# Pass 2 of a graph and attention layer: q by pairs of 64x64 products on two row halves, and the tile loop written out

## The chip, the cores and the metric

The kernel runs on one core of a Trainium2 chip. The core has five engines with instruction streams of their own: TensorE (PE; its weight loads are listed apart as PEld), VectorE (DVE), ScalarE (ACT), GpSimd (POOL) and SyncE (SP), which here only starts DMA transfers. They wait for each other through semaphores. The metric is the device time of one execution in microseconds (us), the median of several runs.

## The reference

For 10,000 rows of 1024 numbers the layer computes a graph convolution, a linear attention and a small gated feed-forward network. Cut to what matters here:

```python
xn = _layernorm(x, axis=-1)
x = x + gnn(xn, edge_index, W, b) + mix(xn[None], Wq, Wk, Wv, Wo)[0]
x = x + ffn(_layernorm(x, axis=-1)[None], ...)[0]

# mix: 16 heads of 64 columns
q = einsum('bhsd,hde->bhse', x, Wq)          # a 64x64 matrix for each head
phi_q = elu(q) + 1.0
kv = einsum('bhsd,bhse->bhde', phi_k, v);  k_sum = sum(phi_k, axis=2)
z = einsum('bhsd,bhd->bhs', phi_q, k_sum)
ctx = einsum('bhsd,bhde->bhse', phi_q, kv) / (z[..., None] + EPS)
return combined @ Wo
```

## The kernel before, in words

A tile is 128 rows; there are 79 (NT), the last with 16 rows. After a preparation, pass 1 walks all tiles, gathers k and v into 64x64 matrices for each head and adds the edges of the graph. A middle part folds these matrices and Wo into one matrix M of 1024x1024. Pass 2, which this change touches, walks the tiles again and makes the output.

For accuracy each f32 operand of a large product stands as two f16 parts, high and low, and a product is made three times: high x high, high x low, low x high. In pass 2 TensorE makes for each tile t:

- mix(t, 0) to mix(t, 7) (lines 942 to 961): y @ W + a @ M, in two halves of 512 output columns, each in four quarters of 12 products. y is the tile with the graph sum, a is phi_q divided by z. Quarters 0 and 1 of a half take y, 2 and 3 take a. The halves go to PSUM banks 4 and 5.
- q for tile t+1 (lines 973 to 984), between mix parts 0 and 1. Wq is held block diagonal: chunk c is 128x128 and has heads 2c and 2c+1 as two 64x64 blocks with zeros beside them. The eight chunks take 24 products of 128 rows and 128 columns (lines 964 to 966). Chunks 0 to 3 go to bank 2 and 4 to 7 to bank 3, and q_done counts up after each bank.
- two transposes and one more product for tile t-2 (lines 991, 993) between mix parts 2 and 3; they need sh3 and hw of VectorE.
- the feed-forward products for tile t-2 (lines 1002 to 1008, again lines 964 to 966, now with hwT) between mix parts 4 and 5. They wait for hwT_hi and sh3T of ScalarE (h_hi) and hwT_lo of VectorE (h_lo).
- the gate products for tile t-1 (lines 1013 to 1016) between mix parts 5 and 6.

The program is written by hand: each engine runs its own `step(t)` in a fixed order, and semaphores with counts tie the engines. When mix(t-1, 7) is done, VectorE reads its half (L1303 to L1309, `mixed(p, 1)`), takes mean and variance (L1369 to L1372), GpSimd makes the reciprocal root (L596, L598), ScalarE normalises (L731, L735) and makes exp(min(q, 0)) - 1 in two halves of three instructions (L742, L744, L746). VectorE meanwhile does the gate arithmetic (`gate_out`, to L1358), then phi = max(q, that) in two halves (L1382), multiplies with the sums of k (L1388, operand ksb), adds by head (L1391), takes the reciprocal (L1394, L1396), and then writes hwT_lo (L1399). After it come the first half of the next output (L1303 again) and the low parts of the three staged operands (L1293, `low`). GpSimd divides phi by z (L602); ScalarE writes a's high part (L764), VectorE its low part (L1293 with wvreg), and SyncE starts a DMA transpose of both, which gives aT.

Pass 2 runs through `walk2`: five steps written out, a hardware loop of 25 turns with three steps each (L381), and the rest written out. In the loop, counts of semaphores and tile numbers come from registers, so engines carry register instructions there. SyncE's part was written out already.

Of the kernel before, what the change touches and what calls it, by code (L numbers as in the profile page):

```python
# [5 lines left out]
ALU = mybir.AluOpType  # L6
# [69 lines left out]
def gps_layer(nc, x, src, dst, gnn_W, gnn_b, Wq, Wk, Wv, Wo, w_in, w_out, w1, w2, wg, we, gb, eb, out):  # L76
# [23 lines left out]

    P2_FIRST = 3
    P2_TURNS = (NTF - 2 - P2_FIRST) // RING

# [12 lines left out]
    with ExitStack() as ctx:  # L116
# [261 lines left out]
        def walk2(eng, step):  # L378
            for t in range(-2, P2_FIRST):
                step(Tile(t))  # L380
            with eng.Fori(0, P2_TURNS) as i:  # L381
                for u in range(RING):
                    step(Tile(P2_FIRST + u, i))
            for t in range(P2_FIRST + RING * P2_TURNS, NT + 2):
                step(Tile(t))
# [19 lines left out]
        def _(sp):  # L405
# [71 lines left out]
            def step(t):  # L477
# [13 lines left out]
                if n.within(NT):  # L491
                    wait(sp, mix_done, count_of(o, 2, 2))
                    sp.wait_ge(a_lo, count_of(n, 1, 1))
                    turn(aT[n.slot], as_, aT_loaded[n.slot])
# [114 lines left out]
        def _(act):  # L609
# [96 lines left out]
            for h in range(2):  # L706
                act.activation(ksb[:, h * HALF:(h + 1) * HALF], bank(h), ACT.Copy).then_inc(mid_act, 1)
# [18 lines left out]
            def step(t):  # L726
# [9 lines left out]
                if n.within(NT):  # L736
                    wait(act, a_lo, count_of(t, 1, 1))
# [23 lines left out]
                if n.within(NT):  # L761
                    act.wait_ge(a_ready, count_of(n, 1, 1))
                    wait(act, aT_loaded[t.slot], t.turn * 16 + 16)
                    act.activation(as_[:, 0, :], phi[:, :], ACT.Copy, scale=s_a).then_inc(a_hi, 1)  # L764
# [8 lines left out]
        def _(pe):  # L773
# [194 lines left out]
            def step(t):  # L968
# [4 lines left out]
                if prep:  # L973
                    if t.base == -1:
                        pe.wait_ge(wq_split, 2)
                        pe.wait_ge(m_lo_done, 2 * C)
                    pe.wait_ge(xT_loaded, count_of(n, 16, 16))
                    for h in range(2):
                        wait(pe, elu_ready, count_of(t, 2, h + 1))
                        for c in range(CH):  # L980
                            cc = h * CH + c
                            mm = thrice(wide(2 + h, P, c), xT[:, cc, :], xT[:, C + cc, :], wq_hi[:, cc, :],
                                        wq_lo[:, cc, :], True, True)
                        mm.then_inc(q_done, 1)
# [40 lines left out]
        def _(dve):  # L1025
# [334 lines left out]
            def step(t):  # L1360
# [49 lines left out]
                if prep:  # L1410
                    low(n, a_hi, a_lo, as_, phi[:, :], s_a)
# [35 lines left out]
```

## Time and profile before

| | us |
|---|---|
| median of 3 runs | 2777.2 (2776.17 to 2778.91) |
| the profiled execution | 2776.5 |
| its span | 2774.8 |
| PE busy | 2648.6 (95%) |
| PE weight loads | 1643.6 (59%) |
| DVE busy | 2272.6 (82%) |
| ACT busy | 1273.3 (46%) |
| POOL busy | 382.7 (14%) |

The span is the profiled execution from its first to its last instruction; 1.7 us lie around it. Matmul records overlap, since each lasts longer than the distance to the next: the pace of TensorE is read from the starts of neighbouring records. A line such as L964 is a line of the kernel; lines 964 to 966 stand in a helper and serve three uses, told apart by their operands (xT for q, hwT for the feed-forward products, nT for the gate). Pass 2 takes the span from about 573 us to its end.

### The profile page before, as it was taken

How to read it: one execution, taken by the hardware profiler on the slowest of the kernel's cores; microseconds unless marked ns; L12 is line 12 of the kernel's file. 1: busy time of each engine (PE TensorE's matmuls, PEld its weight loads, DVE VectorE, ACT ScalarE, POOL GpSimd, SP SyncE). 2: the span in 40 equal slices, each digit the busy share in tenths (PEclk: the TensorE clock that was granted, in tenths of full speed). 3: DMA queues.
4: the chain of work that ended last, by engine and by line, in shares of the span. 5: the costliest groups of instructions: out<-in, count | busy, mean ns of one | idle time of the engine just before them, and what ended most of it. 6: DMA issues, size and time to landing. Idle time of an engine off the chain costs nothing.

```text
span 2774.8 us, 49611 instructions
## 1 busy us (share of the span) xinstructions
PE 2648.6 (95%) x16454; PEld 1643.6 (59%) x16454; DVE 2272.6 (82%) x5164; ACT 1273.3 (46%) x1821; POOL 382.7 (14%) x595
## 2 busy tenths in 40 slices
PE   5899999869999999999999999999999999999997
PEld 4788888735555555555555555555555555555554
DVE  6678888768888888888888888888888888888884
ACT  1688888644344343434344343434343443434341
POOL 2134333101010101101010101101010101011010
PEclk9899999889999999999999999999999999999998
DMA  9985556445656555565656565555656555555641
GB/s 294 362 290 153 153 157 158 139 92 121 152 122 146 127 142 132 132 143 121 151 117 147 125 146 128 139 136 128 145 120 151 121 145 128 143 131 134 143 95 47
DMA packets 736557, 406.15 MB, mean 146 GB/s; under 512 B 678702, under 2 KB 678702, under 8 KB 736376
## 3 DMA queue, kind: packets, MB, share of 16 engines
q1 hardware_dynamic: 720072, 342.59, 51.0%
q10 hardware_dynamic: 10672, 41.94, 3.8%
q0 software_dynamic: 5760, 20.97, 3.3%
q8 instruction: 26, 0.43, 0.1%
q14 instruction: 27, 0.22, 0.0%
HBM read 146.38 MB, written 93.39 MB: 86 GB/s over the span
## 4 chain that ended last, share of the span: by engine, by line
PE 82%; DVE 8%; issue 3%; DMA 3%; ACT 2%; POOL 1%; DVEq 0%; ACTq 0%; SPq 0%; POOLq 0%
PE ps L955 19%; PE ps L957 19%; PE ps L958 19%; PE ps L964 5%; PE ps L965 5%; PE ps L966 5%; DMA agg_rows<-xn,e_idx 2%; PE ps L876 2%; DVE stats L1119 1%; PE ps L1007 1%; PE ps L892 1%; PE ps L991 1%; ACT mreg L649 1%; DVE mreg L1179 1%; PE ps L993 1%
## 5 line engine op out<-in xcount | busy, mean ns | idle before, releaser
L955 PE MATMUL ps<-w_hi,zreg 128*128 128x512 f16 x1264 | 480.7, 380 | 0.0
L957 PE MATMUL ps<-w_lo,zreg 128*128 128x512 f16 x1264 | 479.5, 379 | 0.0
L958 PE MATMUL ps<-w_hi,zreg 128*128 128x512 f16 x1264 | 479.3, 379 | 0.0
L957 PE MATMUL ps<-mreg,zreg 128*128 128x512 f16 x1264 | 479.1, 379 | 0.0
L958 PE MATMUL ps<-mreg,zreg 128*128 128x512 f16 x1264 | 479.1, 379 | 0.0
L955 PE MATMUL ps<-mreg,zreg 128*128 128x512 f16 x1264 | 479.0, 379 | 0.0
L760 ACT ACTIVATE greg<-greg,sc 128x1024 f16<-128x1024 f32 x79 | 90.7, 1148 | 429.6 <-DVE greg L1407 429.6
L602 POOL TENSOR_TENSOR phi<-phi,z 128x1024 f32<-128x1024 f32 x79 | 151.2, 1915 | 858.9 <-DVE z L1396 858.9
L731 ACT ACTIVATE xn<-zreg,mv 128x1024 f32<-128x1024 f32 x79 | 98.0, 1241 | 363.9 <-POOL mv L598 363.9
L767 ACT ACTIVATE exb<-exb 128x73 f32<-128x73 f32 x79 | 21.0, 265 | 467.4 <-DVE exb L1324 467.4
L955 PEld LDWEIGHTS ps<-w_hi,zreg 128*128 128x128 f16 x1264 | 123.8, 98 | 151.4 <-issue 20.9
L958 PEld LDWEIGHTS ps<-w_hi,zreg 128*128 128x128 f16 x1264 | 123.8, 98 | 149.6 <-issue 0.8
L958 PEld LDWEIGHTS ps<-mreg,zreg 128*128 128x128 f16 x1264 | 123.7, 98 | 149.2
L957 PEld LDWEIGHTS ps<-mreg,zreg 128*128 128x128 f16 x1264 | 123.6, 98 | 131.7
L957 PEld LDWEIGHTS ps<-w_lo,zreg 128*128 128x128 f16 x1264 | 124.0, 98 | 130.9 <-issue 0.3
L955 PEld LDWEIGHTS ps<-mreg,zreg 128*128 128x128 f16 x1264 | 123.5, 98 | 130.9
L596 POOL TENSOR_TENSOR mv<-mv,mhalf 128x1 f32<-128x1 f32 x79 | 42.7, 540 | 1143.3 <-DVE mv L1372 1143.3
L1303 DVE SCALAR_TENSOR_TENSOR zreg<-ps,sc,xreg 128x512 f32<-128x512 f32 x158 | 117.7, 745 | 89.9 <-PE ps L958 89.9
L1306 DVE SCALAR_TENSOR_TENSOR zreg<-wkb,rowsum,zreg 128x512 f32<-128x512 f32 x158 | 173.9, 1101 | 15.4
L1293 DVE SCALAR_TENSOR_TENSOR wvreg<-phi,sc,wvreg 128x1024 f16<-128x1024 f32 x79 | 101.4, 1284 | 86.4 <-ACT wvreg L764 86.3
L892 PE MATMUL ps<-wkb,phi 128*128 128x128 f32 x1264 | 157.6, 278 | 13.9 <-DVE mreg L1179 12.4
L876 PEld LDWEIGHTS ps<-mreg 128*128 128x128 f32 (+1 forms) x1264 | 150.5, 191 | 21.0 <-issue 18.7
(269 smaller groups left out, 5805.8 us busy)
## 6 DMA issues: line engine op xcount, KB each, us to landing
xreg<-in_x_dram SPq DMA_DIRECT2D x156, 512.0 KB, 3.6
greg<-agg_rows SPq DMA_DIRECT2D x78, 512.0 KB, 4.3
out_dram<-zreg SPq DMA_DIRECT2D x78, 512.0 KB, 3.3
agg_rows<-zreg ACTq DMA_DIRECT2D x10, 2048.0 KB, 14.7
agg_rows<-zreg ACTq DMA_DIRECT2D x16, 1024.0 KB, 5.0
zreg<-in_L_gnn_W_dram SPq DMA_DIRECT2D x1, 4096.0 KB, 15.1
agg_rows<-zreg ACTq DMA_DIRECT2D x1, 4096.0 KB, 13.6
zreg<-in_L_mix_Wo_dram SPq DMA_DIRECT2D x2, 1536.0 KB, 9.4
```

The lines of the kernel that those rows point to most:

```text
L602: pool.tensor_tensor(p3, p3, z16[:, :, None].to_broadcast([P, H, DH]), ALU.mult)\
L876: mm = pe.matmul(bank(4 + c // 3)[:, (c % 3) * (P + 1):(c % 3 + 1) * (P + 1)], phi1[t.slot][0:rows, c * P:(c + 1) * P], xn1[t.slot][0:rows ...
L892: mm = pe.matmul(wide(2 + h, P, c), x1T[:, h * CH + c, :], wkbd[:, h * CH + c, :], start=True, stop=True)
L955: pe.matmul(bank(4 + h), lhs[:, c, :], u_hi[:, c, cols], start=(quarter == 0 and c == 0), stop=False)
L957: pe.matmul(bank(4 + h), lhs[:, c, :], u_lo[:, c, cols], start=False, stop=False)
L958: mm = pe.matmul(bank(4 + h), lhs[:, C + c, :], u_hi[:, c, cols], start=False, stop=(quarter == 3 and c == C - 1))
L964: pe.matmul(o, l_hi, r_hi, start=start, stop=False)
L965: pe.matmul(o, l_hi, r_lo, start=False, stop=False)
L966: return pe.matmul(o, l_lo, r_hi, start=False, stop=stop)
L1293: dve.scalar_tensor_tensor(staged[:, 1, :], full, scale, staged[:, 0, :], ALU.mult, ALU.subtract)\
L1303: dve.scalar_tensor_tensor(x_, bank(4 + h), t_inv, xin[t.slot][:, cols], ALU.mult, ALU.add)\
L1306: dve.scalar_tensor_tensor(x_, bias_b[:, cols], rowsum[:, bass.ds(t.n, 1)], x_, ALU.mult, ALU.add)\
```

## The change

TensorE's q. Each chunk's block-diagonal product becomes two products: head 2c with partitions 0 to 63 of xT and of Wq, head 2c+1 with partitions 64 to 127. Each has 64 rows, the same 128 columns of weights (the rows of the tile) and 64 moving columns. The pair is issued one behind the other, for each of the three high and low combinations, and the two write to different banks: bank 2 gets the even heads, bank 3 the odd ones. q_done now counts up twice at the end of q, and TensorE waits for both halves of elu_ready before q.

Order of heads. phi, ksb and z16 now hold the even heads first and then the odd ones. The old order is made again where a is staged: ScalarE writes its high part through a permuted view, and VectorE's low part is made by two instructions, one for each parity, so a_lo counts up by two for each tile.

Loop. walk2 writes all 81 steps out. The diff:

```diff
-    P2_FIRST = 3
-    P2_TURNS = (NTF - 2 - P2_FIRST) // RING
...
         def walk2(eng, step):
-            for t in range(-2, P2_FIRST):
-                step(Tile(t))
-            with eng.Fori(0, P2_TURNS) as i:
-                for u in range(RING):
-                    step(Tile(P2_FIRST + u, i))
-            for t in range(P2_FIRST + RING * P2_TURNS, NT + 2):
+            for t in range(-2, NT + 2):
                 step(Tile(t))
...
                     wait(sp, mix_done, count_of(o, 2, 2))
-                    sp.wait_ge(a_lo, count_of(n, 1, 1))
+                    sp.wait_ge(a_lo, count_of(n, 2, 2))
...
             for h in range(2):
-                act.activation(ksb[:, h * HALF:(h + 1) * HALF], bank(h), ACT.Copy).then_inc(mid_act, 1)
+                act.activation(ksb[:, :].rearrange("p (i c d) -> p c i d", i=2, c=C)[:, h * CH:(h + 1) * CH],
+                               bank(h).rearrange("p (c i d) -> p c i d", i=2, d=DH), ACT.Copy).then_inc(mid_act, 1)
...
                 if n.within(NT):
-                    wait(act, a_lo, count_of(t, 1, 1))
+                    wait(act, a_lo, count_of(t, 2, 2))
...
                     wait(act, aT_loaded[t.slot], t.turn * 16 + 16)
-                    act.activation(as_[:, 0, :], phi[:, :], ACT.Copy, scale=s_a).then_inc(a_hi, 1)
+                    act.activation(as_[:, 0, :].rearrange("p (c i d) -> p i c d", i=2, d=DH),
+                                   phi[:, :].rearrange("p (i c d) -> p i c d", i=2, d=DH), ACT.Copy, scale=s_a)\
+                        .then_inc(a_hi, 1)
...
                     pe.wait_ge(xT_loaded, count_of(n, 16, 16))
-                    for h in range(2):
-                        wait(pe, elu_ready, count_of(t, 2, h + 1))
-                        for c in range(CH):
-                            cc = h * CH + c
-                            mm = thrice(wide(2 + h, P, c), xT[:, cc, :], xT[:, C + cc, :], wq_hi[:, cc, :],
-                                        wq_lo[:, cc, :], True, True)
-                        mm.then_inc(q_done, 1)
+                    wait(pe, elu_ready, count_of(t, 2, 2))
+                    for c in range(C):
+                        for k in range(3):
+                            for i in range(2):
+                                rows = slice(i * DH, (i + 1) * DH)
+                                x_, w_ = xT[rows, c + (C if k == 2 else 0), :], (wq_lo if k == 1 else wq_hi)
+                                mm = pe.matmul(wide(2 + i, DH, c), x_, w_[rows, c, rows],
+                                               start=(k == 0), stop=(k == 2))
+                                if k == 2 and c == C - 1:
+                                    mm.then_inc(q_done, 1)
...
                 if prep:
-                    low(n, a_hi, a_lo, as_, phi[:, :], s_a)
+                    dve.wait_ge(a_hi, count_of(n, 1, 1))
+                    hi, lo = [as_[:, k, :].rearrange("p (c i d) -> p i c d", i=2, d=DH) for k in range(2)]
+                    for i in range(2):
+                        dve.scalar_tensor_tensor(lo[:, i], phi[:, i * HALF:(i + 1) * HALF].rearrange(
+                            "p (c d) -> p c d", d=DH), s_a, hi[:, i], ALU.mult, ALU.subtract).then_inc(a_lo, 1)
```

TensorE before, in a written-out step of the tail, at q; L958 ends a quarter of mix, lines 964 to 966 with xT are q:

```order
L958 MATMUL ps<-w_hi,zreg 128x512
L964 MATMUL ps<-wq_hi,xT 128x128 [waits elu_ready,xT_loaded]
L965 MATMUL ps<-wq_lo,xT 128x128
L966 MATMUL ps<-wq_hi,xT 128x128
L964 MATMUL ps<-wq_hi,xT 128x128
```

TensorE after, at the same place (line 979 is q, line 953 ends the quarter):

```order
L953 MATMUL ps<-w_hi,zreg 128x512
L979 MATMUL ps<-wq_hi,xT 128x64 [waits elu_ready,xT_loaded]
L979 MATMUL ps<-wq_hi,xT 128x64
L979 MATMUL ps<-wq_lo,xT 128x64 x2
L979 MATMUL ps<-wq_hi,xT 128x64 x4
L979 MATMUL ps<-wq_lo,xT 128x64 x2
```

Each product of 128 moving columns has become two of 64, and the wait for elu_ready in the middle of q is gone.

VectorE before, in the loop, from phi to the operand of the feed-forward products (hwT_lo):

```order
L1293 SCALAR_TENSOR_TENSOR ns<-xn,ns 128x1024 [waits n_hi,gate_chain]
L1381 ISA
L1382 SCALAR_TENSOR_TENSOR phi<-ps,sc,phi 128x512 [waits qexp_done]
L1381 REGISTER_ALU
L1382 SCALAR_TENSOR_TENSOR phi<-ps,sc,phi 128x512 [waits qexp_done]
L1388 SCALAR_TENSOR_TENSOR phi<-phi,ksb 128x1024 [waits elu_ready]
L1390 REGISTER_ALU
L1391 TENSOR_REDUCE z<-phi 128x16 [waits z_chain]
L1393 REGISTER_ALU
L1394 TENSOR_SCALAR z<-z 128x16 [waits z_chain]
L1395 REGISTER_ALU
L1396 RECIPROCAL z<-z 128x16 [waits z_chain]
```

VectorE after, in a middle step, from the product with ksb (now L1386) past hwT_lo (now L1397) to the low part of a, which is staged in wvreg (L1412):

```order
L1386 SCALAR_TENSOR_TENSOR phi<-phi,ksb 128x1024 [waits elu_ready]
L1389 TENSOR_REDUCE z<-phi 128x16 [waits z_chain]
L1392 TENSOR_SCALAR z<-z 128x16 [waits z_chain]
L1394 RECIPROCAL z<-z 128x16 [waits z_chain]
L1397 TENSOR_TENSOR hwT_lo<-ps,hwT_hi 128x256 [waits h_hi]
L1301 SCALAR_TENSOR_TENSOR zreg<-ps,sc,xreg 128x512 [waits stored0,mix_done]
L1304 SCALAR_TENSOR_TENSOR zreg<-wkb,rowsum,zreg 128x512 [waits mix_read]
L1307 BN_STATS stats<-zreg 128x6 [waits xp_ready]
L1405 SCALAR_TENSOR_TENSOR greg<-xn,dis,greg 128x1024 [waits g_loaded,xn_ready]
L1291 SCALAR_TENSOR_TENSOR greg<-xn,greg 128x1024 [waits x_hi]
L1412 SCALAR_TENSOR_TENSOR wvreg<-phi,sc,wvreg 128x8x64 [waits a_hi]
L1412 SCALAR_TENSOR_TENSOR wvreg<-phi,sc,wvreg 128x8x64
```

The register instructions are gone, and the low part of a takes two instructions.

## Rows read from the trace of the kernel before

**Rows 1.** Windows view: us; busy us of PE, PEld, DVE, ACT, POOL; PEclk, DMA, GB/s.

```profile
700.00:2600.00 1900.00, 1900.00 (x11321) 1060.50 (x11319) 1622.20 (x3559) 772.53 (x1049) 184.54 (x210) 1.00 0.57 135
```

**Rows 2.** Timeline of TensorE, a steady tile: start, length, engine, line, operands, idle before.

```profile
1518.92 0.22 PE L964 MATMUL ps<-wq_hi,xT 128*128 128x128 f16 x1
...
1520.26 0.38 PE L955 MATMUL ps<-w_hi,zreg 128*128 128x512 f16 x1
...
1522.85 0.38 PE L955 MATMUL ps<-mreg,zreg 128*128 128x512 f16 x1
...
1546.10 0.22 PE L964 MATMUL ps<-wq_hi,xT 128*128 128x128 f16 x1
```

**Rows 3.** Timeline of all engines, one tile of the written-out tail.

```profile
2658.70 0.38 PE L958 MATMUL ps<-mreg,zreg 128*128 128x512 f16 x1
...
2659.18 0.75 DVE L1303 SCALAR_TENSOR_TENSOR zreg<-ps,sc,xreg 128x512 f32<-128x512 f32 x1 [1.19 <-PE ps L958]
...
2662.68 0.19 POOL L598 TENSOR_TENSOR mv<-mv 128x1 f32<-128x1 f32 x1
...
2665.15 0.67 ACT L742 ACTIVATE phi<-ps,sc 128x512 f32<-128x512 f32 x1
...
2666.61 0.18 DVE L1358 CAST sh<-hs 128x32 fp32r<-128x32 f32 x1
...
2667.81 0.14 PEld L991 LDWEIGHTS ps<-ident,hw 128*128 128x128 f32 x1
...
2669.07 0.75 DVE L1382 SCALAR_TENSOR_TENSOR phi<-ps,sc,phi 128x512 f32<-128x512 f32 x1 [0.36 <-ACT phi L746]
...
2672.75 0.36 DVE L1399 TENSOR_TENSOR hwT_lo<-ps,hwT_hi 128x256 fp32r<-128x256 f32 x1
...
2673.43 0.19 PEld L964 LDWEIGHTS ps<-w_hi,hwT_hi 128*128 128x128 f32 x1
...
2673.88 0.39 PE L965 MATMUL ps<-w_lo,hwT_hi 128*128 128x512 f32 x1
```

**Rows 4.** Timeline, the third tile of a turn of the loop.

```profile
1325.55 0.38 PE L958 MATMUL ps<-mreg,zreg 128*128 128x512 f16 x1
...
1339.84 0.37 DVE L1399 TENSOR_TENSOR hwT_lo<-ps,hwT_hi 128x256 fp32r<-128x256 f32 x1
...
1340.44 0.19 PEld L964 LDWEIGHTS ps<-w_hi,hwT_hi 128*128 128x128 f32 x1 [0.28 <-issue]
...
1340.78 0.39 PE L965 MATMUL ps<-w_lo,hwT_hi 128*128 128x512 f32 x1
```

**Rows 5.** Waits from 700 to 2600 us: who waited: us, times, longest.

```profile
PEld ps L964 <- issue: 6.3, 23, 0.3
```

**Rows 6.** Timeline of TensorE in the preparation, and chain of waits in pass 1.

```profile
84.05 0.27 PE L840 MATMUL ps<-ident,xn 128*128 128x128 f32 x1
84.25 0.39 PE L841 MATMUL ps<-ident,xn 10*128 10x10 f32 x2
...
142.58 0.87 PE ps L870 x8
```

**Rows 7.** Timeline, next tile of the tail; instruction fetches of the page.

```profile
2685.90 0.38 PE L958 MATMUL ps<-mreg,zreg 128*128 128x512 f16 x1
...
q8 instruction: 26, 0.43, 0.1%
```

**Rows 8.** VectorE's groups, 700 to 2600 us: count, busy, mean ns, idle before.

```profile
L1306 DVE SCALAR_TENSOR_TENSOR zreg<-wkb,rowsum,zreg 128x512 f32<-128x512 f32 x140 | 154.6, 1104 | 14.4
L1382 DVE SCALAR_TENSOR_TENSOR phi<-ps,sc,phi 128x512 f32<-128x512 f32 x140 | 104.7, 748 | 28.8 <-ACT phi L746 28.8
...
L1293 DVE SCALAR_TENSOR_TENSOR wvreg<-phi,sc,wvreg 128x1024 f16<-128x1024 f32 x70 | 89.9, 1284 | 78.4 <-ACT wvreg L764 78.4
```

**Rows 9.** ScalarE's groups over the whole span.

```profile
L658 ACT ACTIVATE mreg<-xreg,mv_slot 128x1024 f32<-128x1024 f32 x79 | 98.1, 1242 | 53.1 <-PE ps L876 49.0 <-POOL mv_slot L542 3.8
...
L718 ACT ACTIVATE xn<-xreg,mvt 128x1024 f32<-128x1024 f32 x79 | 97.5, 1234 | 1.8 <-DMA xreg<-in_x_dram 1.8
```

## The prediction

> **What bounds the kernel now.** I read the page first, then pass 2 alone. The windowed view shows TensorE busy for all of the 1900 us from 700 to 2600, at a granted clock of 1.00, with VectorE at 1622 us, 85% [rows 1]. So the period of a tile is, at first sight, TensorE's own stream. Its timeline gives that period: the q products of two neighbouring tiles start at 1518.92 and 1546.10, 27.18 us apart. Within it the 24 products of q take 1518.92 to 1520.26, 1.34 us or 55.8 ns each, and twelve products of 512 columns take 1520.26 to 1522.85, 215.8 ns each [rows 2]. So 384 columns more cost 160 ns, 0.417 ns each, and a product of 64 columns would stream in 55.8 - 26.7 = 29.1 ns.
>
> "TensorE always busy" is not yet "TensorE alone sets the time": a saving on it counts only until some wait of its own ends last. So I looked for the wait with the least slack. It is the one in front of the feed-forward products (L964 on hwT), which needs hwT_lo from VectorE (L1399). VectorE gets there along a fixed path that starts where TensorE ends a tile (last L958): L1303, the rsqrt on GpSimd (L598), normalisation and phi on ScalarE (L731 to L746), the z chain, L1399. In a tile of the written-out tail the last L958 starts at 2658.70, L1303 at 2659.18, L598 at 2662.68, ScalarE's L742 at 2665.15, VectorE's second L1382 at 2669.07 after 0.36 of waiting for ScalarE, and L1399 ends at 2672.75 + 0.36 = 2673.11, 14.41 us after the start of that L958. TensorE loads the weights for L964 at 2673.43 and starts L965 at 2673.88, 15.18 us after it [rows 3]. That is 0.32 us between the operand and the load, and part of it is the way of the signal. How much, the third tile of each turn of the loop tells: there L1399 ends at 1339.84 + 0.37 = 1340.21, the load starts at 1340.44, late by a stall, and L965 follows at 1340.78, 15.23 us after its L958 [rows 4]. So an operand that comes last costs 0.23 to 0.24 us to the load and 0.34 from there to L965. The waits show that load as late 23 times in 70 tiles, once in each turn of three [rows 5]. The real slack is therefore 0.32 - 0.24 = 0.08 us in the tail and less in the loop, where ScalarE and VectorE carry register instructions. Two rings of almost the same length stand beside each other: TensorE's stream (27.2 us), and TensorE's second half-tile behind the long chain.
>
> **The change, part by part.** (a) q. 24 products of 128 rows and 128 columns become 48 of 64 rows and 64 columns, in pairs on the two row halves, each with its own weight load. No row of before shows two products side by side. Bounds: beside each other, a pair costs one stream, 24 x 29.1 ns = 0.70 us; one behind the other, 48 x 29.1 = 1.40 us; if loads or issue allow no product faster than today's q products, 48 x 55.8 = 2.68 us. I take 0.70: the trace shows that a weight load runs under the product before it, and that a 128-column f16 product with its load fits in 55.8 ns. The two ends are the nearest rows I have, so 1.40 and 2.68 stay as cases.
>
> (b) Entering and leaving the half-array form, twice a tile. The nearest rows are the products on 10 rows in the preparation: the 128-row transpose L840 starts at 84.05 and the 10-row product behind it at 84.25, 0.20 us later, where transposes follow each other in 0.87 / 8 = 0.109 [rows 6]. So one crossing costs 0.09; two are 0.18, the lower bound 0. The Trainium skill ("TensorEngine Tiling (Array Packing)", Key Properties) says that changing the tiling mode drains TensorE; by that the 0.09 is real and is paid again on the way out, and the trace agrees as far as one direction goes. Against this change speaks also its "Performance Considerations": about 60 cycles of overhead for each product, so that a small free dimension gains nothing; 64 columns stand just above that, and a pair would then gain only by running beside its partner.
>
> q therefore costs 0.70 + 0.18 = 0.88 instead of 1.34 and frees 0.46 us of TensorE.
>
> (c) What of it reaches the end. With q shorter by 0.46, TensorE would load L964 at 14.73 - 0.46 = 14.27 us, but hwT_lo allows it at 14.41 + 0.24 = 14.65 and L965 at 14.65 + 0.34 = 14.99. Nothing in the chain from the last L958 to L1399 starts from q: ScalarE's L742 starts at 6.45 us, behind its own normalisation, while q was done at about 4 (2.8 for the last product and the first quarter, 1.34 for q). So the period falls by 15.18 - 14.99 = 0.19 us and no more; the other 0.27 becomes a stall of TensorE at L964. A shorter q than this gains nothing further.
>
> (d) The loop written out. The tail, already written out, runs from L958 at 2658.70 to L958 at 2685.90 in 27.20 us [rows 3, 7], the period of the loop, so the branch costs TensorE nothing by itself. What goes is the late third tile, 15.23 against 15.18, at 25 turns 1.2 us. The chain also takes its tail length everywhere, which is what (c) used. TensorE's instructions then have to be fetched all the way; the page shows 26 fetches in 0.1% of the DMA time [rows 7], and the tail, which has to be fetched as well, ran at the same period. I cost it at nothing; its cover is the stream itself, where most products take 216 ns each, and a fetch that came late would be a visible gap in it.
>
> (e) VectorE's low half of a in two instructions of 512 instead of one of 1024: 2 x 0.748 - 1.284 = +0.21 us by L1382, at most 2 x 1.104 - 1.284 = +0.92 by L1306 [rows 8]. It lies behind L1399 and before the next L1303, where VectorE now idles 1.19 us for TensorE [rows 3]. The period takes 0.19 of that, so 1.00 is left over 0.21 to 0.92: hidden. ScalarE's high half writes by heads; a 1024 write with a permuted row (L658) costs 1.242 against 1.234 plain (L718) [rows 9]: nothing. The transpose of a starts some 0.2 us later; its readers come in the second quarter of the next tile.
>
> (f) q_done comes for both halves at the end of q, and elu_ready is waited for in full at its start. VectorE's second L1382, the last reader of banks 2 and 3, starts at 2669.07, some 19 us ahead of the next q; ScalarE reads q 2 us after it is done. Nothing. sh3 (L1358), ready at 2666.61 + 0.18, is needed by the load of L991 at 2667.81, 1.02 us later [rows 3]; less 0.24 for the signal and 0.46 for the earlier arrival, 0.3 us are left.
>
> **Sum.** About 75 tiles of the 79 are in steady state: 75 x 0.19 = 14.3 us, and 1.2 for the third tiles: 15.5. From the profiled execution (2776.5, span 2774.8; the median of the runs is 2777.2, 0.7 above) that is 2761.0.
>
> **Rivals.**
> 1. No pairing (the slower side). Both halves share what issues or loads them, and the 48 products come one behind the other: 1.40 + 0.18 = 1.58 against 1.34, +0.24 us in each of 79 tiles, 19 us, less 1.2 for the loop: 2794. It decides from a pair time of 48 ns on ((1.34 - 0.18) / 24); above that each ns costs 1.9 us in all. For it: no row shows two products at once, and each half brings its own load. Against: loads already hide. With products no faster than today's, q is 2.68: +1.52 a tile, 2895.
> 2. Half pairing. A pair takes 41 to 49 ns, q frees -0.02 to 0.17, and the time lies between 2763 and 2777, about 2772.
> 3. No cap. If the chain to L1399 were to shrink with q, all 0.46 would count: 75 x 0.46 + 1 = 35 us, 2741. Against it: the third tiles show the stall already with nothing saved.
> The Trainium skill ("TensorE: Matmul & The Clock Gate", the table "Why this matters for your kernels") says that small-K products on distinct row groups run concurrently, starting 4 ns apart or less. By that the pair costs about one stream, which is the 0.70 of (a); nothing in this trace shows it.
>
> **How the numbers follow.** Forecast (paired, capped) 0.50; half pairing 0.14; no pairing 0.26; far slower 0.06; no cap 0.04. A change under about 0.2%, 5.5 us, can't be told from none here. Faster: 0.50 + 0.04 + a quarter of half pairing, 0.57; within 0.2%: 0.11; slower: 0.32. The predicted time is 2761. The forecast's own range is 2757 to 2766 (slack of 0.02 us either way, the number of steady tiles); to leave out no more than 2 in 10 the range has to reach the serial case: 2755 to 2797.
>
> **What would show it.** Right: q takes about 0.9 us from its first product to the next 512-column product, pairs start within a few ns of each other; the period is 27.0; TensorE idles about 0.25 us ahead of L964 in every tile, and the waits name hwT_lo (L1399 of before) or the issue there; VectorE's idle before L1303 falls from 1.2 to about 0.8. Wrong in (a): starts spaced 29 ns or more one by one. Wrong in (b): gaps before the first q product or the product after the last. Wrong in (c): a period below 26.9. Wrong in (e): VectorE without idle before L1303.

## The result, and the profile after

The changed kernel takes 2751.6 us (median of 4 runs, 2749.5 to 2752.6), against 2776.9 for the kernel before. The ratio is 0.9903, with a 95% interval of 0.9891 to 0.9915: 25 us faster, 1%. The forecast was 15.5 us, the range 2755 to 2797; the time lies below it. The profiled execution took 2751.2 us with a span of 2748.8.

The windowed view of the kernel after, 700 to 2600 us, in the columns of [rows 1], reads:

```profile
700.00:2600.00 1900.00, 1900.00 (x13180) 1023.89 (x13178) 1661.57 (x3680) 783.75 (x1065) 187.19 (x213) 1.00 0.61 138
```

It looks like [rows 1]: TensorE busy all the time, granted clock 1.00. A busy share of 100% doesn't tell where a tile's time went; the instructions done in the same 1900 us do: ScalarE, whose work per tile is unchanged, has 1065 against 1049, one tile of some 15 more.

The timeline of TensorE at q in a steady tile of after (a group of rows with xN holds N products; L979 is q, L950, L952 and L953 are L955, L957 and L958 of before):

```profile
1615.05 0.38 PE L953 MATMUL ps<-w_hi,zreg 128*128 128x512 f16 x1
1615.36 0.20 PE L979 MATMUL ps<-wq_hi,xT 64*128 64x64 f16 x2
1615.40 0.19 PE L979 MATMUL ps<-wq_lo,xT 64*128 64x64 f16 x2
...
1616.04 0.19 PE L979 MATMUL ps<-wq_hi,xT 64*128 64x64 f16 x2
1616.16 0.39 PE L950 MATMUL ps<-w_hi,zreg 128*128 128x512 f16 x1
```

Here the two products of a pair start 3 to 4 ns apart and pairs follow each other every 29.1 ns. q takes 1615.36 to 1616.16, 0.807 us in finer time, instead of 1.340 [rows 2]. From the last 512-column product to the first q product 0.312 us pass instead of 0.216 [rows 2], and from the last pair to the next 512-column product 0.126, where another pair would have followed after 0.029: by these two distances a crossing costs 0.096 us on the way in and 0.097 on the way out. In each direction one more distance is 0.010 longer than the others of its kind: from the first pair to the second, and from the first to the second 512-column product behind q (0.226 instead of 0.216). A whole crossing is therefore 0.107 us, and q frees 1.340 - 0.807 - 0.096 - 0.010 = 0.43 us of TensorE a tile.

The timeline of all engines at the feed-forward products of the same tile (its last mix product L953 starts at 1612.45; L1397 makes hwT_lo and is L1399 of before; L959 and L960 are L964 and L965):

```profile
1612.45 0.38 PE L953 MATMUL ps<-mreg,zreg 128*128 128x512 f16 x1
...
1612.93 0.75 DVE L1301 SCALAR_TENSOR_TENSOR zreg<-ps,sc,xreg 128x512 f32<-128x512 f32 x1 [0.65 <-PE ps L953]
```

```profile
1626.51 0.36 DVE L1397 TENSOR_TENSOR hwT_lo<-ps,hwT_hi 128x256 fp32r<-128x256 f32 x1
...
1626.94 0.19 PEld L959 LDWEIGHTS ps<-w_hi,hwT_hi 128*128 128x128 f32 x1 [0.30 <-issue]
...
1627.28 0.39 PE L960 MATMUL ps<-w_lo,hwT_hi 128*128 128x512 f32 x1
...
1639.28 0.38 PE L953 MATMUL ps<-mreg,zreg 128*128 128x512 f16 x1
```

Three things matter here. L1397 ends at 1626.51 + 0.36 = 1626.87, 14.41 us after L953 started, as before [rows 3]. The load for L959 starts at 1626.94, only 0.07 us after it. And the period is 1639.28 - 1612.45 = 26.83 us, where before had 27.19 to 27.20. The waits of the same stretch show that load held up in every tile, not in one of three as in [rows 5], and VectorE's wait for the last mix product at 0.64 us a time (45.6 / 71):

```profile
DVE zreg L1301 <- PE ps L953: 45.6, 71, 0.7
PEld ps L979 <- issue: 30.1, 71, 0.4
PEld ps L959 <- issue: 21.5, 71, 0.3
```

### The profile page after: what moved, and what is told of

It is laid out like the page before. It is cut to its first block, busy times and chain, and to the rows that moved or that the text cites. A ratio compares the mean times of both kernels' runs of the same rounds, so it can differ in the third digit from the quotient of the medians.

```text
span 2748.8 us, 49206 instructions
## 1 busy us (share of the span) xinstructions
PE 2621.1 (95%) x18350; PEld 1585.4 (58%) x18350; DVE 2291.4 (83%) x5243; ACT 1273.0 (46%) x1821; POOL 382.5 (14%) x595
## 4 chain that ended last, share of the span: by engine, by line
PE 82%; DVE 8%; DMA 3%; issue 3%; ACT 2%; POOL 1%; DVEq 0%; ACTq 0%; SPq 0%; POOLq 0%
PE ps L950 20%; PE ps L953 19%; PE ps L952 19%; PE ps L959 4%; PE ps L960 4%; PE ps L961 4%; DMA agg_rows<-xn,e_idx 2%; PE ps L979 2%; PE ps L871 2%; DVE stats L1117 1%; PE ps L1005 1%; PE ps L887 1%; DVE mreg L1177 1%; PE ps L989 1%; PE ps L991 1%
## 5 line engine op out<-in xcount | busy, mean ns | idle before, releaser
L950 PE MATMUL ps<-w_hi,zreg 128*128 128x512 f16 x1264 | 482.5, 382 | 1.2 <-DMA zreg<-greg 1.2
L952 PE MATMUL ps<-w_lo,zreg 128*128 128x512 f16 x1264 | 480.6, 380 | 0.0
L953 PE MATMUL ps<-w_hi,zreg 128*128 128x512 f16 x1264 | 480.6, 380 | 0.0
L952 PE MATMUL ps<-mreg,zreg 128*128 128x512 f16 x1264 | 479.1, 379 | 0.0
L953 PE MATMUL ps<-mreg,zreg 128*128 128x512 f16 x1264 | 479.1, 379 | 0.0
L950 PE MATMUL ps<-mreg,zreg 128*128 128x512 f16 x1264 | 479.0, 379 | 0.0
L950 PEld LDWEIGHTS ps<-w_hi,zreg 128*128 128x128 f16 x1264 | 123.6, 98 | 157.3 <-issue 21.7
L953 PEld LDWEIGHTS ps<-w_hi,zreg 128*128 128x128 f16 x1264 | 124.0, 98 | 150.4 <-issue 1.9
L953 PEld LDWEIGHTS ps<-mreg,zreg 128*128 128x128 f16 x1264 | 123.6, 98 | 149.2
L952 PEld LDWEIGHTS ps<-w_lo,zreg 128*128 128x128 f16 x1264 | 124.1, 98 | 131.6 <-issue 1.4
L952 PEld LDWEIGHTS ps<-mreg,zreg 128*128 128x128 f16 x1264 | 123.6, 98 | 131.8
L950 PEld LDWEIGHTS ps<-mreg,zreg 128*128 128x128 f16 x1264 | 123.5, 98 | 130.9
L1304 DVE SCALAR_TENSOR_TENSOR zreg<-wkb,rowsum,zreg 128x512 f32<-128x512 f32 x158 | 181.5, 1149 | 5.6
L1412 DVE SCALAR_TENSOR_TENSOR wvreg<-phi,sc,wvreg 128x512 f16<-128x512 f32 x158 | 111.7, 748 | 86.4 <-ACT wvreg L757 86.3
```

What stands on the lines that cost most here:

```text
L950: pe.matmul(bank(4 + h), lhs[:, c, :], u_hi[:, c, cols], start=(quarter == 0 and c == 0), stop=False)
L952: pe.matmul(bank(4 + h), lhs[:, c, :], u_lo[:, c, cols], start=False, stop=False)
L953: mm = pe.matmul(bank(4 + h), lhs[:, C + c, :], u_hi[:, c, cols], start=False, stop=(quarter == 3 and c == C - 1))
L1304: dve.scalar_tensor_tensor(x_, bias_b[:, cols], rowsum[:, bass.ds(t.n, 1)], x_, ALU.mult, ALU.add)\
L1412: dve.scalar_tensor_tensor(lo[:, i], phi[:, i * HALF:(i + 1) * HALF].rearrange("p (c d) -> p c d", d=DH), s_a, hi[:, i], ALU.mult, ALU.sub ...
```

## The experiments

Ratios are of each kernel to the kernel before, measured side by side with it on the same chip. All periods are counted from last mix product to last mix product in the steady part. The loop of the kernel before has 24 turns (tiles 3 to 74, by P2_TURNS and by the 24 branches in VectorE's trace of pass 2), not 25.

**1. The loop written out, alone** (q stays 24 products).

```
-            for t in range(-2, P2_FIRST):
-                step(Tile(t))
-            with eng.Fori(0, P2_TURNS) as i:
-                for u in range(RING):
-                    step(Tile(P2_FIRST + u, i))
-            for t in range(P2_FIRST + RING * P2_TURNS, NT + 2):
+            for t in range(-2, NT + 2):
                 step(Tile(t))
```

> The kernel before with the loop of pass 2 written out and nothing else; q stays 24 products of 128 columns. Theory (TensorE's own stream sets the period before): only the late load in the first step of each turn goes, 27.208 to 27.193 us a tile over 75 tiles, about 1.1 us, so 2775 to 2776. Rival (the chain over VectorE was the bound before and the written-out loop shortens it by 0.08 to 0.2 us a tile): 6 to 15 us less, 2762 to 2771. Rival (fetching the written-out code costs): slower than before.

Measured: 2778.9 us beside 2778.2 of the kernel before, ratio 1.0000 (0.9991 to 1.0010). The late tiles are gone: 27.193 us in every tile, and the 74 tiles from 3 to 77 take 2012.30 us instead of 2013.36, 1.05 us less. The medians can't show so little. In the profiled execution nothing is left of it at the end, because the part behind tile 77 takes 62.93 us instead of 61.69. The timelines of TensorE at the feed-forward products of tile 77, of the kernel before and then of this one, show why:

```profile
2753.80 0.39 PE L964 MATMUL ps<-w_hi,hwT_hi 128*128 128x512 f32 x1
2754.03 0.39 PE L965 MATMUL ps<-w_lo,hwT_hi 128*128 128x512 f32 x1
2754.26 0.40 PE L966 MATMUL ps<-w_hi,hwT_lo 128*128 128x512 f32 x1
```

```profile
2752.20 0.63 PE L961 MATMUL ps<-w_hi,hwT_lo 128*128 128x512 f32 x1
2752.62 0.63 PE L959 MATMUL ps<-w_hi,hwT_hi 128*128 128x512 f32 x1
2753.05 0.63 PE L960 MATMUL ps<-w_lo,hwT_hi 128*128 128x512 f32 x1
```

The same products follow each other in 0.23 us before and in 0.43 us here. In both kernels TensorE falls to the lower of its two clock levels, 1.2 instead of 2.4 GHz, after the idle time of the emptying pipeline; in the kernel before the higher level is back almost 2 us sooner. The windows of the tail, in the columns of [rows 1], show it in the granted clock, 0.87 in the kernel before (first row) and 0.81 here:

```profile
2725.00:2750.00 25.00, 16.10 (x89) 9.50 (x88) 13.46 (x41) 3.10 (x5) 0.74 (x2) 0.87 0.12 33
```

```profile
2725.00:2750.00 25.00, 16.09 (x86) 9.93 (x85) 12.21 (x39) 3.11 (x5) 0.73 (x2) 0.81 0.12 34
```

The kernel after has this longer end too, 62.97 us. But writing out the loop doesn't bring it by itself. In run 8, whose loop is written out as well, the end takes 61.08 us, and its window is below; in shift_16 of run 5, which keeps the loop, it takes 63.13.

```profile
2725.00:2750.00 25.00, 16.33 (x91) 9.38 (x89) 13.81 (x41) 3.10 (x5) 0.74 (x2) 0.86 0.14 37
```

Over all kernels here the end takes 61.1 to 63.2 us, with the loop or without it. What does go with the written-out loop is the time outside the span: 2.5 to 2.7 us in every execution here, against 1.7 to 1.8 in the kernel before.

**2. The pairs, with the loop kept** (the changed kernel with the loop of before put back).

> The changed kernel with the loop of pass 2 kept as it was; q in pairs of 64x64. Theory (the wait for hwT_lo is the next limit, and its price is 0.24 us in the one step of a turn where it stands in separate register instructions and 0.07 elsewhere): periods of about 27.24, 26.86 and 26.92 us in the three steps of a turn, mean 27.0, about 15 us less than before, 2761 to 2762, and TensorE's load for the feed-forward products 0.24, 0.07 and 0.07 us behind the end of hwT_lo. Rival (the loop has no part in it): as the changed kernel, period 26.83, 2752.

Measured: 2901.0 us, ratio 1.0441 (1.0424 to 1.0459), where 2761 was expected. This was the surprise of the study. Two tiles of a turn have periods of 26.9 us and the third about 33. VectorE's timeline at the end of a turn, its wait in the waits from 700 to 2600 us, and the instruction fetches of the page (L1309 is L1303 of before; the last mix product started at 755.11):

```profile
760.25 0.75 DVE L1309 SCALAR_TENSOR_TENSOR zreg<-ps,sc,xreg 128x512 f32<-128x512 f32 x1 [5.36 <-issue]
...
DVE zreg L1309 <- issue: 116.7, 22, 5.4
...
q14 instruction: 142, 1.16, 0.2%
q8 instruction: 28, 0.46, 0.1%
```

VectorE starts 5.1 us after the product instead of 0.42 to 0.51, and "issue" says that it waited for nothing that the profile shows. The trace holds the branch at the turn's end and then nothing on VectorE for 4.6 us. The queue q14 fetches five pieces of 8 KB in every turn (1.16 MB / 142 = 8.2 KB each), where before it fetched 27 in all, one in about 290 us. TensorE's queue q8 hardly changes, although TensorE's body is the one that grew most. VectorE executes 292 instructions in a turn, register instructions included, where before has 289: the low part of a is two instructions in each of three tiles. At this point three explanations stood open: the pairs on TensorE, the length of VectorE's body, its place in the code.

**3. The same without the two instructions for a's low part** (one instruction, unpermuted; it leaves out the change of order, so the output is wrong and only the time counts).

> The kernel with the pairs and the loop of pass 2 kept (2901.0 us), but VectorE's low part of a written by one unpermuted instruction instead of two, so that VectorE's program is that of the kernel before; the low part then stands in another order of channels than the high part, so the output is not the reference's. Theory (VectorE's loop body has grown by three instructions, and with them it no longer runs on without fetching code): the 4.6 us stall at the end of each turn of the loop goes, the period is that of the pairs with 0.165 us more for TensorE's wait in one tile of three, 26.9 us, and the time is 2753 to 2760 us. Rival (TensorE's longer loop body, or the order of the halves, is what costs): the time stays near 2900 us.

Measured: 2762.3 us, ratio 0.9939 (0.9922 to 0.9955); the stall is gone and q14 has 27 fetches. So the pairs on TensorE are not the cause. The mean period is 27.01 us; I had expected 26.9 and 2753 to 2760 us, and the difference is taken up with run 6.

**4. The kernel before with a's low part in two instructions**, everywhere, and then only outside the loop.

```
-                    low(n, a_hi, a_lo, as_, phi[:, :], s_a)
+                    for i in range(2):
+                        cols = slice(i * HALF, (i + 1) * HALF)
+                        dve.scalar_tensor_tensor(as_[:, 1, cols], phi[:, cols], s_a, as_[:, 0, cols],
+                                                 ALU.mult, ALU.subtract).then_inc(a_lo, 1)
```

> The kernel before with one edit: the low part of a is written by two instructions of VectorE of 512 columns each instead of one of 1024; q stays 24 products, the loop stays. Theory (it is the size of VectorE's loop body): the stall of 4.6 to 5 us per turn of the loop appears here too, 24 turns, 2778 + 24 x 5 = about 2895 us. Rival (the stall belongs to the pairs on TensorE): 2777 to 2780 us, no change, since VectorE has 0.9 us of idle time per tile for the 0.2 us.

> The kernel before with the low part of a split in two instructions only in the steps ahead of the loop and behind it; inside the loop it is one. VectorE's loop body is as long as before, but begins four instructions later. Theory (the size of the body decides): no change, 2777 us, and the stall only with the body split. Rival (the place at which the body begins or ends in the code decides): the stall of about 5 us per turn, about 2895 us.

Measured: 2897.6 us, ratio 1.0424 (1.0405 to 1.0443), and 2892.6 us, ratio 1.0410 (1.0393 to 1.0428). So q need not be touched: an edit on VectorE of 0.2 us per tile, hidden in its idle time, costs 120 us. The second run seemed to say that place alone decides. The trace shows otherwise: inside the loop I had let the single instruction raise its semaphore by two, and VectorE's turn shows 15 EVENT_SEMAPHORE records instead of 12. Each increment by two comes with an instruction of its own, so this body has 292 instructions as well and lies where that of the first run lies. The run tells nothing on place.

**5. Place alone.** The kernel before, with n memsets of one element more in VectorE's setup, long before pass 2, for n = 4, 16 and 48; and experiment 2 with n = 40.

```
+            for k in range(n):
+                dve.memset(pad[:, k:k + 1], 0.0).then_inc(consts_dve, 1)
```

> The kernel before, pass 2 and its loop untouched; four memsets of one element each on VectorE are added in the setup at the start of the kernel, so that all later code of VectorE stands four instructions further on. Theory (where the loop's body stands among the 8 KB pieces in which code is fetched decides): about 5 fetches in each turn of the loop and a stall of 4.6 to 5 us in each of the 24 turns, 2778 + 24 x 4.7 = 2885 to 2900 us. Rival (the stall came with what was changed in or around the loop): 2777 to 2780 us.

> The kernel before, pass 2 and its loop untouched, with 16 one-element memsets more on VectorE in the setup. Theory (pieces of 128 instructions; the loop's body, 289 instructions, is held as long as it lies in three pieces and is fetched anew in every turn when it lies in four; from the runs so far its last instruction stands 5 to 10 instructions ahead of a piece's end in the kernel before): 16 more push its end over the edge while its start is still short of one, so about 5 fetches and 4.6 to 5 us per turn, 2880 to 2900 us. Rival (only the length of the body decides, and 289 instructions are held wherever they stand): 2777 to 2781 us.

> As the run with 16 memsets more, with 48. Theory: the start of the body has passed the next edge too, it lies in three pieces again, no stall, 2777 to 2782 us. Rival (code of VectorE that ends further on, or a longer program, is what costs): as slow as with 16 or slower.

> The kernel with the pairs and the loop of pass 2 kept, which took 2901.0 us, with 40 one-element memsets more on VectorE in the setup. Its loop body is the same, three instructions longer than that of the kernel before, and stands 40 further on. Theory (128 instructions of 64 bytes are one 8 KB piece; the body of some 280 fits in three pieces from most starts and lies across four from a few, and 40 takes it past the edge): the stall goes altogether and the time is that of the run with VectorE's program unchanged, 2760 to 2764 us, although more instructions are executed. Rival (the longer body is what costs): the time stays near 2900 us.

| run | body starts, ends later than in before by | body | time, us | ratio (95%) |
|---|---|---|---|---|
| shift_4 | 4, 4 | 289 | 2779.8 | 1.0001 (0.9991 to 1.0010) |
| low split outside | 4, 7 | 292 | 2892.6 | 1.0410 (1.0393 to 1.0428) |
| shift_16 | 16, 16 | 289 | 2866.0 | 1.0309 (1.0288 to 1.0329) |
| pairs_in_loop_shift_40 | 44, 47 | 292 | 2761.8 | 0.9936 (0.9919 to 0.9952) |
| shift_48 | 48, 48 | 289 | 2777.8 | 0.9995 (0.9985 to 1.0005) |

Positions are in VectorE's executed instructions, up to the first turn; low_split_before and pairs_in_loop lie at 4, 7 too. Shift_4 missed its expectation, which counted run 4's second kernel as a body of 289; shift_16 and shift_48, forecast after that, came out on the side of place, though shift_16 with 87 us for the 102 to 122 of its theory. Sixteen memsets that cost nothing themselves make the kernel 87 us slower, and 48 do not. The waits of shift_16 from 700 to 2600 us, and its instruction fetches:

```profile
DVE zreg L1306 <- issue: 95.6, 22, 4.4
...
q14 instruction: 142, 1.16, 0.1%
```

The picture that fits all of them: in the kernel after, q14 shows a series of fetches that lie 128 of VectorE's instructions apart on the mean (34 steps over 4347 instructions, with other fetches of the same queue between them), so a piece of 8 KB holds 128. A body of 289 lies in three pieces or, from some starts, in four. If its last instruction stands 4 to 6 short of a piece's edge in the kernel before, then 4 more keep it in three, 7 and 16 push it into four, and 44 or 48 bring its start past an edge, in three again. (The expectation of shift_16 has 5 to 10, from a count taken one turn too late.) The traces bear the edge out. Counted from the start of the kernel, the first turn ends with VectorE's instruction 2267 in the kernel before and 2271 in shift_4, which run freely, and with 2274 and 2283 in the kernels that stall; pairs_in_loop_shift_40 and shift_48, whose bodies begin at 2023 and 2027 and go on past that point, fetch a piece there, at 2276 and 2273. In four pieces, five are fetched anew in each turn. The place is shown by the runs; that the limit is a number of pieces held at once is my reading, and how VectorE keeps them was not tested apart. The Trainium skill ("Runtime: NRT & Kernel Launch", Instruction fetch mechanics) says that a taken branch to a target outside the held window waits for a fetch, and that kernels prefer full unrolling for it; the stall at the branch agrees, with 4.6 us. The same section of the Trainium skill gives 16 KiB for a block; q14 shows 8.2 KB a fetch.

**6. What the loop costs the pairs when nothing stalls.** pairs_in_loop_shift_40 does the same work as the kernel after and takes 10 us more. Its periods are 26.87, 26.92 and 27.24 us, on the mean 27.01 against 26.83; the expectation of run 2 had 26.86, 26.92 and 27.24. Its timeline in the first step of a turn (the one that [rows 4] calls the third tile) and in the second (L1408 makes hwT_lo, L968 is L964 of before):

```profile
1741.54 0.37 DVE L1408 TENSOR_TENSOR hwT_lo<-ps,hwT_hi 128x256 fp32r<-128x256 f32 x1
...
1742.14 0.19 PEld L968 LDWEIGHTS ps<-w_hi,hwT_hi 128*128 128x128 f32 x1 [0.70 <-issue]
...
1768.57 0.36 DVE L1408 TENSOR_TENSOR hwT_lo<-ps,hwT_hi 128x256 fp32r<-128x256 f32 x1
...
1769.00 0.19 PEld L968 LDWEIGHTS ps<-w_hi,hwT_hi 128*128 128x128 f32 x1 [0.33 <-issue]
```

From the operand's end to the load: 1742.14 - 1741.91 = 0.23 us in the one, 1769.00 - 1768.93 = 0.07 in the other. In finer time 0.236 and 0.071. The order of TensorE's instructions says what the first has more. Here are the same places of the kernel before, first step of a turn and second:

```order
1029 L958 MATMUL ps<-w_hi,zreg 128x512
1030 L999 ISA
1031 L73 ISA [waits h_lo,h_hi]
1032 L964 MATMUL ps<-w_hi,hwT_hi 128x512 [waits out_ready]
...
1363 L958 MATMUL ps<-w_hi,zreg 128x512
1364 L964 MATMUL ps<-w_hi,hwT_hi 128x512 [waits out_ready,h_lo,h_hi]
```

At the first step of a turn a count to wait for is worked out in a register (L73), and that instruction stands behind the wait for h_lo. The trace has both in the sequencer ahead of the weight load (PEldq): hwT_lo ends at 1741.906, a semaphore instruction (L1007) runs from 1741.946 for 0.051 us, the register instruction from 1742.051 for 0.042, and the load starts at 1742.142.

```profile
L1007 PEldq EVENT_SEMAPHORE  x1: 51/51/51, 1741.9 to 1741.9; - x1
L73 PEldq FUSED_REGOPS  x1: 42/42/42, 1742.1 to 1742.1; - x1
```

In the other step, as in written-out code, a single semaphore instruction holds the wait. It ends at 1768.976, 0.047 us behind hwT_lo, and the load follows 0.025 later. The 0.165 us are this, and [rows 4] of the kernel before is such a step.

This is less than a third of what the loop costs here, 0.53 us a turn. Most of the rest is the chain on the other engines: from the last mix product to the end of hwT_lo pass 14.65, 14.44 and 14.49 us in the three steps, and 14.41 to 14.42 in every tile of the kernel after. That makes 0.33 us a turn.

**7. hwT_lo made earlier.** The changed kernel, with the block of L1397 moved on VectorE right behind the two operations that read q's banks, ahead of the z chain.

```
+                if last:
+                    dve.wait_ge(h_hi, count_of(o, 2, 2))
+                    dve.tensor_tensor(hwT_lo[...], ps[:, 0, 0:2 * P], hwT_hi[...], ALU.subtract).then_inc(h_lo, 1)
+                if prep:
                     if t.base == -1:
...
                     dve.reciprocal(z16[:, :], z16[:, :]).then_inc(z_chain, 1)
-                if last:
-                    (the same block)
```

> The changed kernel with hwT_lo made on VectorE right behind the second half of phi, ahead of the product with ksb and the sums by head, instead of behind them; nothing is left out. Theory (TensorE is held by hwT_lo for 0.076 us a tile in the changed kernel and by nothing else): the period falls from 26.833 to 26.756 us, 5.8 us in all, 2745 to 2746, and the load for the feed-forward products starts with the product before it. Rival (another wait is late next: sh3 at L991, or VectorE's own ring): period stays at 26.80 to 26.83, 2750 to 2752.

> The same kernel as the version with the low part of the gated weights made earlier, run again beside the others of this call: 2741 to 2748 us, period 26.793 us, by either theory.

Measured: 2743.5 us, ratio 0.9872 (0.9855 to 0.9888); measured again 2748.4 us, ratio 0.9885 (0.9868 to 0.9901). By its interval this version beats the kernel before. Both medians are below that of the changed kernel too, by 3 to 8 us, but the second interval overlaps that kernel's 0.9891 to 0.9915; what is firm is the period. The period is 26.793 us in every tile, 0.04 below the kernel after. The load for L959 now starts with its predecessor's product:

```profile
1705.51 0.38 PE L953 MATMUL ps<-w_hi,zreg 128*128 128x512 f16 x1
1705.51 0.19 PEld L959 LDWEIGHTS ps<-w_hi,hwT_hi 128*128 128x128 f32 x1
```

So 26.793 is TensorE's stream with the pairs and no wait, and the cap that the prediction saw exists, but only 0.04 us high. The theory had 26.756, the stream of before less 0.437 us for q. Of the missing 0.037, 0.010 are the late second product behind q, which that 0.437 leaves out, and 0.025 lie between the first feed-forward product on hwT and the mix product behind them (3.447 us against 3.422 in run 1). I have no cause for these 0.025.

**8. The same block moved in a kernel without pairs** (loop written out).

> The kernel before with the loop written out and hwT_lo made early, q as 24 products of 128 columns. Theory (TensorE's stream alone is the bound without the pairs): the same time as the loop written out alone, 2775 to 2776, period 27.193. Rival (hwT_lo held the kernel before as well): 3 us or more below it.

Measured: 2776.2 us, ratio 0.9992 (0.9983 to 1.0002), period 27.193: without the pairs TensorE's stream sets the time and an earlier operand is worth nothing.

**9. The halves not in turns** (24 products on rows 0 to 63, then 24 on rows 64 to 127; q_done counts up after each half).

```
-                    for c in range(C):
-                        for k in range(3):
-                            for i in range(2):
+                    for i in range(2):
+                        for c in range(C):
+                            for k in range(3):
```

> The changed kernel with q's 48 products issued half by half: 24 on rows 0 to 63, then 24 on rows 64 to 127, instead of in turns. Theory (only two products on different halves run side by side; two on the same half follow each other at 29.1 ns): q takes 48 x 29.1 = 1.40 us and 0.2 us of crossings, the period is 27.19 + 0.26 - 0.03 = 27.4 us and the time 2790 to 2800 us. Rival (a product of 64 rows by 64 columns costs half of 29 ns by itself, and the pairing is not what gains): q stays near 0.8 us and the time near 2752 us.

Measured: 2791.7 us, ratio 1.0049 (1.0032 to 1.0066), q 1.404 us, period 27.38. Its timeline (xN: N products that the view puts in one row; from 1607.95 to 1608.05 one half hands over to the other, and there products of both run side by side):

```profile
1607.36 0.20 PE L979 MATMUL ps<-wq_hi,xT 64*128 64x64 f16 x1
1607.40 0.19 PE L979 MATMUL ps<-wq_lo,xT 64*128 64x64 f16 x1
...
1607.96 0.22 PE L979 MATMUL ps<-wq_hi,xT 64*128 64x64 f16 x3
1608.00 0.20 PE L979 MATMUL ps<-wq_lo,xT 64*128 64x64 f16 x2
```

Products on one half follow each other at 29.1 ns, the interval of the pairs. The whole gain is the two of a pair running beside each other. This has the cost of rival 1 of the prediction, which had put it at 2794. The two of a pair differ in their rows and in the bank they write; whether they would also run side by side with one bank for both was not tried.

**10. q in two pieces** (version 7, with chunks 0 to 3 ahead of mix(t, 0) and 4 to 7 behind it; that part has 12 products, not the 48 that the expectation names).

```
+                    qpart(0, CH)
+                if now:
+                    mix(t, 0)
+                if prep:
+                    qpart(CH, C)
```

> The version with the low part of the gated weights made earlier (2743.5 us), with q's pairs issued in two pieces, chunks 0 to 3 ahead of the first 48 products of the mix and chunks 4 to 7 behind them. The same products, but the array goes over to half rows and back twice a tile instead of once. Theory (each crossing costs 0.096 us whatever is issued): 0.19 us more per tile, period 26.99 us, 15 us more over 79 tiles, about 2758 us. Rival (what was read as a crossing is the wait for operands at the start of q): 2743 to 2746 us.

Measured: 2766.6 us, ratio 0.9954 (0.9937 to 0.9970), period 27.007, beside 2748.4 and 26.793 for version 7, measured with it. The theory had 26.99 and 2758. Two more crossings cost 0.214 us a tile, 0.107 each, which is the whole crossing read from the timeline of the kernel after. It is the change of form that costs, not the start of q.

## Why the prediction was right, and where it failed

(a) and (b), q. 24 pairs at 29.1 ns are the predicted 0.70 us; crossings were put at 0.09, measured at 0.107 each. q frees 0.43 us for the predicted 0.46. Runs 9 and 10 show both terms by themselves.

(c), what of it reaches the end, is the step that failed. Its mechanism holds: the load for L964 waits for hwT_lo in every tile, as the waits of after show, and run 7 lifts the wait by making hwT_lo earlier. What was mis-sized is one term, "an operand that comes last costs 0.23 to 0.24 us to the load". I took it from the third tile of a turn [rows 4], the only place in the trace of before where that operand came last, and applied it to all tiles. It is 0.071 us. The other 0.165 are a register instruction that stands behind the wait there, in the first step of a turn, and in no other step (run 6). With 0.07, the prediction's own sum gives L965 at 14.41 + 0.07 + 0.34 = 14.82 (measured 14.82) instead of 14.99, 0.36 us a tile and not 0.19; 75 x 0.36 + 1.2 = 28 us, 2748. So of the 0.43 us that q frees, 0.40 come through in run 7 and 0.36 here; the predicted stall of 0.27 is worth 0.04. The sign that the prediction named for this step, a period below 26.9, is the one that came, with 26.83. Rival 3, no cap, had 2741, close to run 7, but there the chain is not shorter: hwT_lo is only made sooner in it.

There was a second hint that I passed over: the prediction says itself that the loop carries register instructions on ScalarE and VectorE. TensorE carries them too, and at that very wait.

(d), the loop written out. The late tiles are worth 1.05 us for the predicted 1.2, and by itself the written-out loop gains nothing that the medians show (run 1). What I left out altogether is the other side of the comparison: with the pairs in it, the loop costs 10 us even without a stall (run 6), and 150 us where VectorE's body lies badly (run 2). The time after holds neither. The written-out code needs 129 + 70 fetches, and nothing waits for them: run 7 runs at 26.793 us in every tile.

```profile
q8 instruction: 129, 2.11, 0.3%
q14 instruction: 70, 0.57, 0.1%
```

That a fetch costs nothing was right for straight code and says nothing about a loop.

(e) VectorE's two instructions of 512 take 748 ns each (the groups of after), as costed, and are hidden: its wait for the last mix product goes from 1.04 us a tile (72.8 / 70, from the row of the kernel before that is shown here) to 0.64. The same edit inside the loop was the whole of run 4.

```profile
DVE zreg L1303 <- PE ps L958: 72.8, 70, 1.1
```

(f) The load of L991 comes 0.43 us earlier and waits for nothing.

How the 26.0 us of the span come about: 74 tiles take 1985.7 instead of 2013.4 us, 27.65 less; the start up to tile 3 is 0.35 longer and the end behind tile 77 is 1.28 longer. The latter is the clock level as in run 1, and no run shows that the change brings it. The two profiled executions differ by 25.3, because 0.7 us more lie outside the span after.

What stays open: why the clock comes back sooner in the tail of some kernels than of others, why the feed-forward products take 0.025 us longer in run 7, and what VectorE holds of its code. A form of the wait in the loop without the register instruction was not tried.

## What to carry to other kernels

A price read off one place belongs to the code that stands there: before a wait's cost is carried to all tiles, compare the instructions around it, since the first step of a loop's turn may have a wait split over register instructions that no other step has. A short product on half of the array's rows gains only beside a product on the other half, and each change of form costs 0.11 us here, so such products belong in one block. When an engine's loop body grows or moves by a few instructions, look at its instruction fetches and at "issue" waits at the turn's end before anything else.

## What the runs showed of the hardware that I had not expected

- A loop on VectorE of 289 instructions runs free or loses 3.6 us in each turn, by where it stands in the code: 16 instructions further on cost 87 us, 48 cost nothing (run 5). With 292 instructions at a bad place it is 115 to 120 us in all (run 4), and 139 with the pairs (2901.0 against 2761.8).
- Raising a semaphore by two costs VectorE an instruction of its own (15 EVENT_SEMAPHORE records a turn in place of 12, run 4).
- From the end of VectorE's operation to TensorE's load that waited for it pass 0.071 us; with a register instruction behind the wait, 0.236 (run 6).
- A crossing between full and half rows costs TensorE 0.107 us, of which 0.010 fall on the second product or pair behind it (the kernel after, run 10).
- At the hand-over between the halves in run 9, products of both halves run side by side without having been issued in turns.
